# A graph layer with a mixture of experts on one core: the combination moved into the expert loop as an accumulating scatter

**Profile.** How to read it: one execution, slowest core, us unless ns; L and a number is a source line. 1 busy time by engine, 2 the same in 40 slices (tenths; PEclk the granted TensorE clock), 3 DMA queues, 4 the chain that set the end, 5 groups by cost and what they waited for, 6 DMA issues and landing times. The chain is left out here.

```text
span 4077.2 us, 72656 instructions
## 1 busy us (share of the span) xinstructions
PE 3082.6 (76%) x12688; PEld 1679.1 (41%) x12689; DVE 2341.9 (57%) x5390; ACT 1302.1 (32%) x3592; POOL 1827.6 (45%) x2090
## 2 busy tenths in 40 slices
PE   5899999999366667777777777777776899999500
PEld 5755566666222222222333333333333555555300
DVE  4477887777633444444454454454555577777633
ACT  2455211111044344444444444343432022222100
POOL 2255211222255555555545544444442166666554
PEclk9999999999788888889888888888887699999855
DMA  4255201111145555555555544545456022222377
GB/s 154 77 164 163 62 26 36 41 46 51 47 140 159 150 146 159 160 157 154 167 156 167 170 147 146 158 140 164 137 161 230 18 93 93 91 92 90 117 234 223
DMA packets 210473, 518.38 MB, mean 127 GB/s; under 512 B 32241, under 2 KB 44900, under 8 KB 209159
## 3 DMA queue, kind: packets, MB, share of 16 engines
q0 software_dynamic: 93472, 318.59, 26.0%
q1 hardware_dynamic: 109911, 186.56, 14.4%
q10 hardware_dynamic: 7056, 12.85, 0.8%
HBM read 425.86 MB, written 92.02 MB: 127 GB/s over the span
## 5 line engine op out<-in xcount | busy, mean ns | idle before, releaser
L1046 PE MATMUL acc_ps<-rows,W 128*128 128x512 f32 x1908 | 1107.1, 711 | 507.8 <-DVE W L1150 285.4
L929 POOL DMA_INDIRECT rows<-h_rows,idx x954 | 946.6, 992 | 974.8 <-PE acc_ps L1046 608.4
L1046 PEld LDWEIGHTS acc_ps<-rows,W 128*128 128x128 f32 x1908 | 386.0, 224 | 1203.0 <-issue 1046.0
L1144 DVE TENSOR_TENSOR e_top<-e_pos,e_neg 128x384 f32<-128x384 f32 x318 | 169.7, 556 | 489.4 <-ACT e_neg L971 218.7
L970 ACT ACTIVATE e_pos<-pqb,es_col 128x128 f32<-128x128 f32 x954 | 373.2, 391 | 210.8 <-DVE e_top L1144 137.3
L971 ACT ACTIVATE e_neg<-pqb,es_col 128x128 f32<-128x128 f32 x954 | 368.6, 386 | 30.9 <-issue 30.8
L960 ACT COPY idx<-src_col 128x2 int32 x477 | 82.4, 188 | 839.6 <-SPq L911 501.5
L1150 DVE SCALAR_TENSOR_TENSOR W<-window,dst_col,e_top 128x128 f32<-128x128 f32 x954 | 280.1, 346 | 106.3 <-PE acc_ps L1046 92.5
L689 DVE TENSOR_SCALAR masked<-p_window,dst_col,hi_col 128x128 f32<-128x128 f32 x954 | 260.5, 344 | 43.3 <-DVE p_window L681 41.6
L1459 PE MATMUL hid_ps<-w,xsT 128*128 x840 | 210.4, 394 | 56.5 <-ACT xsT L1423 56.0
L667 POOL MEMSET top<- 128x768 f32 x48 | 35.4, 737 | 485.6 <-DVE folded L697 485.6
(11 more groups left out here) (256 smaller groups left out, 4681.7 us busy)
## 6 DMA issues: line engine op xcount, KB each, us to landing
y_rows<-y SPq DMA_DIRECT2D x105, 256.0 KB, 2.0
lo_row<-src_lo SPq DMA_DIRECT2D x102, 256.0 KB, 3.3
rows<-h_rows,idx POOLq DMA_INDIRECT x954
xb<-in_x SPq DMA_DIRECT2D x49, 256.0 KB, 2.7
h_rows<-hb SPq DMA_DIRECT2D x49, 256.0 KB, 2.1
fold_w<-in_x SPq DMA_DIRECT2D x49, 256.0 KB, 2.7
res_rows<-fold_w SPq DMA_DIRECT2D x49, 256.0 KB, 2.0
a_own<-h_rows SPq DMA_DIRECT2D x49, 256.0 KB
```

The source lines that it names most:

```text
L929: nc.gpsimd.indirect_dma_start(G[j][:], None, h_rows, bass.IndirectOffsetOnAxis(ap=idx[:, j:j + 1], axis=0)).then_inc(row_in[j], 16)
L1046: nc.tensor.matmul(acc_ps[s][:], W[:, j, :], G[j][:], start=False, stop=False, skip_group_check=True).then_inc(row_used, 1)
```

**Starting point.**

- time, median of 3 runs: 4079.99 us
- the profiled execution: its time / its span: 4079.26 us / 4077.2 us
- TensorE (PE) busy: 3082.6 us, 76%
- VectorE (DVE) busy: 2341.9 us, 57%
- GpSimd (POOL) busy: 1827.6 us, 45%
- ScalarE (ACT) busy: 1302.1 us, 32%
- mean granted TensorE clock: 0.889 of full speed
- DMA: 518.38 MB, mean 127 GB/s

**Reference program.**

```python
logits = xf @ router_w
gate_vals, idx = jax.lax.top_k(logits, K)          # K = 2
gates = jax.nn.softmax(gate_vals, axis=-1)
out = jnp.zeros_like(xf)
for e in range(E):                                 # 8 experts, D = 512, F = 256
    h = jax.nn.relu(xf @ w1[e] + b1[e]) @ w2[e] + b2[e]
    y = _layernorm(xf + h, gamma[e], beta[e])
    w = jnp.sum(jnp.where(idx == e, gates, 0.0), axis=-1)
    out = out + w[:, None] * y
...
x = x + ...                                        # x2 + out
```

**Change tried.**

- The last loop (combination) is gone, and so are the arrays that fed it. x2 is stored straight into the output.
- The rows of xf are made 8 values longer, and the routing block writes each row's gate for each expert there. A gathered row so brings its gates along.
- In the expert loop each result y is weighted by its gate, and an indirect DMA on GpSimd's queue adds its 128 rows to the output (compute_op=ALU.add). Each scatter waits until the one before it has landed.
- Places of a slot that belong to no row now point to 128 spare rows behind the real ones.
- The first matrix is the stationary operand, so its product comes out transposed, and the hidden layer isn't turned any more. Its bias goes into ScalarE's relu; the matrix product with the bias is gone.
- The first matrix of the slot's expert is loaded for each slot (512 KB) by SyncE, in two buffers. SyncE also copies the slot's row numbers into the small tiles idx_get and idx_add, in four buffers each.
- The scale of the normalisation moves from VectorE to ScalarE, the sum with b2 from GpSimd to VectorE.

`lagged(eng, n, depth, last, r)`, which other stages use as well, yields for each step the tile numbers t, t-1, ... t-depth, with their buffer and round.

```diff
-    x2_rows = dram("x2_rows", [NP, D])
     res_rows = dram("res_rows", [NP, D])
-    xf_rows = dram("xf_rows", [NP, D])
-    y_rows = dram("y_rows", [ST * P, D])
+    xf_rows = dram("xf_rows", [NP + P, D + NE])
...
-                            sp.dma_start(x2_rows[ds(t * P, P), :], x2[s][:]).then_inc(x2_out[s], 16)
+                            sp.dma_start(out[ds(t * P, P), :], x2[s][:]).then_inc(x2_out[s], 16)
...
-            w1 = sb(ex, "w1", [P, NE, KC, F])
...
-            b1 = sb(ex, "b1", [1, NE, F])
+            b1 = sb(ex, "b1", [P, NE, FC])
...
+                    @block.sync
+                    def _(sp):
+                        sp.wait_ge(nobody_ready, 1)
+                        sp.dma_start(xf_rows[NP:NP + P, :], nobody[:]).then_inc(kept, 16)
+                        sp.dma_start(out[NP:NP + P, :], nobody[:, 0:D]).then_inc(kept, 16)
+                        sp.wait_ge(weight_ready, 1)
+                        sp.dma_start(xf_rows[0:NP, D:D + NE].rearrange("(t p) e -> p t e", p=P), weight[:]).then_inc(kept, 16)
+                        sp.wait_ge(kept, 48)
...
+                        V.tensor_tensor(spare[:], pick[:, 0], every_expert(gates[:, 0, :]), ALU.mult)
+                        step(V.tensor_tensor(weight[:], pick[:, 1], every_expert(gates[:, 1, :]), ALU.mult))
+                        V.tensor_tensor(weight[:], weight[:], spare[:], ALU.add).then_inc(weight_ready, 1)
...
-                        step(V.tensor_copy(token_of[:], token_ps[:, 0:P]))
+                        step(V.tensor_scalar(unlisted[:], token_ps[:, 0:P], 0.0, C["nobody"], ALU.is_equal, ALU.mult))
+                        step(V.scalar_tensor_tensor(token_f[:], token_ps[:, 0:P], -1.0, unlisted[:], ALU.add, ALU.add))
+                        step(V.tensor_copy(token_of[:], token_f[:]))
...
+                ring = lambda n, name, shape, dt=F32: [sb(ep, f"{name}{s}", shape, dt) for s in range(n)]
+                R4 = 4
+                rows, gate = ring(R4, "xs", [P, D + NE]), ring(R4, "gate", [P, 2])
+                idx_get, idx_add = ring(R4, "idx_get", [P, 1], I32), ring(R4, "idx_add", [P, 1], I32)
+                w1, rowsT, hidT = ring(2, "w1", [P, KC, F]), ring(2, "xsT", [P, KC, P]), ring(2, "hidT", [P, FC, P])
+                z, zn, y = ring(2, "z", [P, D]), ring(2, "zn", [P, D]), ring(2, "y", [P, D])
...
                 with nc.Block() as block:
                     @block.sync
                     def _(sp):
-                        for s in (0, 1):
-                            sp.sem_inc(y_out[s], 16)
-                        for t, s, i in tiles(sp, ST):
-                            sp.wait_ge(y_ready, t + 1)
-                            sp.dma_start(y_rows[ds(t * P, P), :], y[s][:]).then_inc(y_out[s], 16)
-                        sp.wait_ge(y_out[0], 16 * (ST // 2 + 2))
-                        sp.wait_ge(y_out[1], 16 * (ST // 2 + 1))
+                        for now, _, back2, _, _ in lagged(sp, ST, 4, 1, R4):
+                            if now:
+                                t, b, i = now
+                                if not isinstance(t, int) or t >= R4:
+                                    sp.wait_ge(rows_in[b], 16 * i)
+                                sp.dma_start(idx_get[b][:], token_of[:, ds(t, 1)]).then_inc(get_in[b], 16)
+                                (e,) = experts(sp, t, 1)
+                                sp.wait_ge(hid_done, t + 1)
+                                sp.dma_start(w1[b % 2][:], a["w1"][:, ds(e, 1), :, :].rearrange("p o c f -> p (o c) f")).then_inc(w1_in[b % 2], 16)
+                            if back2:
+                                t, b, i = back2
+                                s, i2 = halves(b, i)
+                                if not isinstance(t, int) or t >= R4:
+                                    sp.wait_ge(y_out[s], 16 * i2 - 16)
+                                sp.dma_start(idx_add[b][:], token_of[:, ds(t, 1)]).then_inc(add_in[b], 16)
 
                     @block.gpsimd
                     def _(pool):
-                        def gather(t, s):
-
-                            hold(pool, T_done, t + 1)
-                            hold(pool, z0_ready, t + 1)
-                            nc.gpsimd.tensor_copy(idx2[s][:], token_of[:, ds(t, 1)]).then_inc(idx_copied, 1)
-                            hold(pool, idx_copied, t + 1)
-                            nc.gpsimd.indirect_dma_start(rows[s][:], None, xf_rows, bass.IndirectOffsetOnAxis(ap=idx2[s][:, 0:1], axis=0)).then_inc(rows_in[s], 16)
...
-                        def base(t, s, i):
-
-                            e = expert(pool, t)
-                            pool.wait_ge(rows_in[s], 16 * i + 16)
-                            pool.wait_ge(z_ready, t + 1)
-                            nc.gpsimd.tensor_tensor(z0[s][:], rows[s][:], b2[:, ds(e, 1), :].rearrange("p o d -> p (o d)"), ALU.add).then_inc(z0_ready, 1)
...
+                        pool.wait_ge(weights_in, 16 * 5)
+                        for now, _, _, _, back4, _, back6 in lagged(pool, ST, 6, 1, R4):
+                            if now:
+                                t, b, i = now
+                                hold(pool, get_in[b], 16 * i + 16)
+                                hold(pool, z0_ready, t + 1)
+                                nc.gpsimd.indirect_dma_start(rows[b][:], None, xf_rows, bass.IndirectOffsetOnAxis(ap=idx_get[b][:, 0:1], axis=0)).then_inc(rows_in[b], 16)
+                            if back4:
+                                t, b, i = back4
+                                s = b % 2
+                                pool.wait_ge(zmv_ready, t + 1)
+                                pool.wait_ge(zrn_ready, t + 1)
+                                nc.gpsimd.tensor_tensor(zsd[s][:, 0:1], zmv[s][:, 1:2], C["ffn_eps"], ALU.add).then_inc(zvar_ready, 1)
+                                pool.wait_ge(zvar_ready, t + 1)
+                                nc.gpsimd.tensor_tensor(zsd[s][:, 1:2], zsd[s][:, 0:1], C["minus_half"], ALU.pow).then_inc(zsd_ready, 1)
+                            if back6:
+                                t, b, i = back6
+                                s, i2 = halves(b, i)
+                                if not isinstance(t, int) or t > 0:
+                                    hold(pool, y_out[1 - s], 16 * i2 + 16 * s)
+                                hold(pool, add_in[b], 16 * i + 16)
+                                hold(pool, y_ready, t + 3)
+                                nc.gpsimd.indirect_dma_start(out, bass.IndirectOffsetOnAxis(ap=idx_add[b][:, 0:1], axis=0), y[s][:], None,
+                                                             compute_op=ALU.add).then_inc(y_out[s], 16)
+                        pool.wait_ge(y_out[0], 16 * (ST // 2 + 1))
+                        pool.wait_ge(y_out[1], 16 * (ST // 2))
+
+                    @block.tensor
+                    def _(pe):
+                        pe.wait_ge(weights_in, 16 * 5)
+                        pe.sem_inc(hid_done, 2)
+                        pe.sem_inc(T_done, 2)
+                        pe.sem_inc(o_done, 2)
+                        for now, back, back2 in lagged(pe, ST, 2, 1, R4):
+                            if now:
+                                t, b, i = now
+                                s = b % 2
+                                pe.wait_ge(rows_in[b], 16 * i + 16)
+                                pe.wait_ge(T_ready, t + 1)
+                                for c in range(KC):
+                                    last = nc.tensor.transpose(T_ps[s][:, c * P:(c + 1) * P], rows[b][:, c * P:(c + 1) * P], C["ident"])
+                                last.then_inc(T_done, 1)
+                            if back:
+                                t, b, i = back
+                                s, i2 = halves(b, i)
+                                pe.wait_ge(T_ready, t + 3)
+                                pe.wait_ge(w1_in[s], 16 * i2 + 16)
+                                pe.wait_ge(hid_ready, t + 1)
+                                for f in range(FC):
+                                    for c in range(KC):
+                                        last = nc.tensor.matmul(hid_ps[s][:, f * P:(f + 1) * P], w1[s][:, c, f * P:(f + 1) * P], rowsT[s][:, c, :],
+                                                                start=(c == 0), stop=(c == KC - 1))
+                                last.then_inc(hid_done, 1)
+                            if back2:
+                                t, b, i = back2
+                                s = b % 2
+                                (e,) = experts(pe, t, 1)
+                                pe.wait_ge(hid_ready, t + 3)
+                                pe.wait_ge(z0_ready, t + 3)
+                                for f in range(FC):
+                                    last = nc.tensor.matmul(o_ps[s][:], hidT[s][:, f, :], w2[:, ds(e, 1), f, :].rearrange("p o d -> p (o d)"),
```

(217 more changed lines are left out.)

17 lines of the change are left out of this document (3 added, 14 removed).

**Effect.** Slower: a run takes 7.4% more time than it did.

The kernel took 4381.57 us (median of 10 runs, 4344.71 to 4394.54) against 4076.55 us before (median of 10, 4050.77 to 4090.96). The ratio is 1.0736, with a 95% interval of 1.0700 to 1.0773: slower by 7.4%.

The account below looks back on a forecast made before the run. The prediction took a queue ring without overlap as the bound: 105 steps of 9.4 us plus 25 us fill and drain, about 1010 us against 835 us, 175 us slower; 4255 us forecast, range 4120 to 4400 us.

Parts of the forecast that it names:

- the ring: Expert loop: scatter, its landing, SyncE's idx_add, idx_get, gather, next scatter never overlap between steps; 9.4 us per step.
- TensorE and VectorE would not set the step: Expert loop: by their work both engines would go on at about 5 us per tile, below the 9.4 us taken.
- The price of a step: Expert loop: one turn of scatter, index copy, gather issue, variance operations and gaps sums to 9.7 us, taken as 9.4 us.
- some gaps may be smaller: Expert loop: the reason given for taking 9.4 us per step in place of the summed 9.7 us.
- the index copy: SyncE's queue in the expert loop: the copy of idx_get takes 2.0 us, priced as the store's.
- the way to the gather: GpSimd in the expert loop: a semaphore gap of 0.8 us before it issues the gather.
- its issue: GpSimd in the expert loop: issuing the gather takes 1.03 us.
- variance and the gap ahead of the scatter: GpSimd in the expert loop: two variance operations of 0.18 and 0.68 us, then a gap of about 0.5 us.
- The 1 us for adding: Scatter in the expert loop: adding was estimated to cost 1 us more than landing like a gather.
- the scatter's term: Expert loop: 3.5 us from issue to landing if like a gather, plus 1 us for adding.
- short hops: Expert loop: scatter 3 us, index copy 1.5 us, gaps near 0.2 us; step 7.2 us, kernel 4025 us; chance of faster 0.2.

**Why the forecast of a slower kernel was right, and its size too small.**

**The main cause.** The change replaces a loop that TensorE bounded (5.7 us per slot) and a combination of 235 us by a loop whose steps can't overlap, 10.7 us each. GpSimd issues a scatter; SyncE waits until it has landed, because it wants the scatter's index buffer back; only after that it copies the index of the next gather; and GpSimd has that gather ahead of the next scatter in its program. The chain of waits goes once round this ring in every step: scatter 4.9 us, SyncE 0.8 us, index copy 1.7 us, GpSimd's way to the gather 1.0 us, its issue 1.0 us, and 1.4 us to the next scatter. 105 steps of 10.67 us are 1120 us, and with fill and drain the loop took 1147.5 us, where loop and combination had taken 850.8 us. The 296.7 us between them are the result, 305 us by the medians.

**Shown by cutting the ring.** With the scatter's index copied two steps later, and nothing else changed, the kernel took 4020.57 us in place of 4381.57 us: a step fell from 10.7 to 7.0 us and the scatters, 47.1% of the chain of waits from 3600 to 3900 us, were gone from it. The same work, with the same adding and the same loads, is then 1.1% faster than the kernel before (ratio 0.9892, 0.9853 to 0.9931), a small gain. So the loss isn't in the idea of the change but in a single wait: a ring of four buffers that is filled four steps ahead of its use leaves no step of slack. What sets the 7.0 us is another ring, in which SyncE waits for the first products ahead of its load and its index copy, which then lands in 2.8 to 4.9 us behind that load.

**The adding.** With a scatter that stores and doesn't add (the sum is left out), it landed in 2.8 us in place of 4.85 us, and the kernel took 4170.81 us, still 108 us more than the kernel before. The adding is thus worth about 210 us of the loss while it stands in the ring; with the ring cut it is still done, and the kernel is faster than before. That each scatter waits until the one before it has landed was no limit here by itself: with the ring cut GpSimd lost 22.3 of 300 us to it, off the chain of waits. The Trainium skill, "DMA: Bandwidth & Descriptors", section "Two DMAs through the same engine are not ordered", says that a DMA which depends on another must be issued only after the other's semaphore, for the queue alone doesn't order them. In no run here were two scatters in flight together, so no run shows the rule; it is why that wait was left alone.

**The loads.** With the first matrix loaded for two slots only (the products with the other experts' matrices are left out), the traffic fell from 97 to 49 GB/s and the kernel to 4353.7 us, the loop by 0.7%. They are beside the ring. Once it is cut, they are part of the next one, as said above.

**What was right in the forecast.** The ring, its members and their order, and that TensorE and VectorE would not set the step: TensorE's granted clock fell from 0.99 to 0.76 of full speed in the loop (between its two levels of 1.2 and 2.4 GHz) where its busy share was 56% in place of 89%, and its busy time rose from 548 to 640 us (at the lower clock, and with 2520 records in place of 2104), yet no work of it is in the ring. The range, 4120 to 4400 us, held the time.

**Which step was mis-sized.** 4255 us were forecast, and the cost 175 us instead of 305 us. The price of a step was put at 9.7 us, and then at 9.4 us because "some gaps may be smaller"; it was 10.67 us. 105 times the 1.27 us between them are 133 us, which is about what the forecast was short of. Term by term, on the step of 10.79 us: the scatter 4.90 us (4.5 us were estimated); SyncE's own way from the landing to the index copy 0.76 us (left out of the sum; 0.50 us of it is the issue of the other index copy, which comes first); the index copy 1.70 us (2.0 us); the way to the gather 0.98 us (0.8 us); its issue 1.02 us (1.03 us); variance and the gap ahead of the scatter 1.43 us (1.36 us). The left-out term and the scatter make up the 1.1 us, and the rounding down by 0.3 us had no row behind it. The 1 us for adding had no row behind it either. Two errors that were made inside the scatter's term met each other: a plain scatter lands faster than the gather that it was priced by (2.8 against 3.5 us), and adding costs more than estimated (2.0 against 1 us). That the term came out only 0.4 us too low is so in part luck, and with it that the time fell inside the range by 18 us (4381.57 of at most 4400 us).

The Trainium skill, "DMA: Bandwidth & Descriptors", section "Anatomy of one DMA — SWDGE (gpsimd) path", gives 2.0 us and bytes / 436e3 for a transfer from GpSimd's queue, 2.6 us for 256 KB by that estimate. The plain scatter's 2.8 us agrees with it nearly; the gather of 256 KB before the change, 3.5 us, doesn't, and the scatter that adds took 4.85 us.

**The way to the other side.** The forecast named short hops (7.2 us a step, 4025 us) as the way to a faster kernel. The hops weren't short. That the loop took 7.0 us a step and the kernel 4020.57 us once the ring was cut doesn't bear this out: there another ring sets the step, and the nearness is chance.

**What to carry to other kernels.**

When a loop is spread over several engines and queues, follow the semaphores round until they meet their own start, and price one turn: a buffer that must be free before its copy is issued ties the copying engine to the last user of the buffer, and everything behind it in that engine's program waits as well. A ring of n buffers that is filled n steps ahead of its use has no slack. Filling it two steps later gave it back here; a longer ring should do the same, but no run tried it. The sign of it was that no engine was busy for more than 56% of the loop, and the chain of waits prints the members of the ring in their order.

**What the runs showed of the hardware that was not expected.**

- An accumulating scatter of 128 rows of 2 KB landed in 4.85 us, the same scatter as a plain store in 2.82 us, and GpSimd's issue of it took 1.63 us in place of 1.06 us.
- A 0.5 KB copy on SyncE's queue landed in 1.7 to 1.8 us with no load ahead of it, in 3.41 us when it was issued 0.4 us behind a 512 KB load on that queue, and in 2.8 to 4.9 us behind such loads in the running loop, where adding scatters are under way too.
